# Squares two steps deep, token placement moved between steps, and the tile table by TensorE, in the intake of a two-layer recurrent and expert kernel

### Which function is being tuned?

```python
def reference(...):
    x = L0_attn_x                                   # (32, 256, 128)
    xn = layernorm(x)
    s = L0_attn_ref(xn, ...)                        # k, v, r projections, wkv scan, output projection
    g = silu(L0_ffn_ref(xn, ...))
    x = x + s * g
    xn = layernorm(x)
    s = L1_attn_ref(xn, ...)                        # 16 heads of 8, all tokens of a sequence
    g = silu(L1_ffn_ref(xn, ...))                   # 4 of 16 routed heads of 64
    return x + s * g

def L0_ffn_ref(x, scale, centroids, up_w, down_w):
    xn = rms_norm(x, scale)
    ids = argmin(nx(xn) + ny(centroids) - 2 * xn @ centroids.T, axis=-1)   # nx, ny: squared norms
    out = 0
    for e in range(8):
        a, g = split(xn @ up_w[e], 2)
        y = (a * silu(g)) @ down_w[e]
        out = where(ids == e, y, out)
    return out + x
```

### What was edited?

The squares of four sequences lie in one buffer, and there are two such buffers instead of a ring of four single ones; ScalarE waits only for the norms of two steps ago, and VectorE sums the norms of a step in one go once all four squares are there. The first three quarters are placed at the head of the next step (3, 5, 7), behind its norms, instead of at the end of steps 2, 4 and 6. The last quarter is routed at the head of step 8, ranked by TensorE early in that step, and placed where it was. The tile table's comparison of 72 tiles with 32 ends, which VectorE did on 2,304 columns, is done with the ends on 32 partitions and 72 columns; TensorE sums it over the partitions with one matrix product in step 9, with weight 1, and 1 - 8 for the last expert of each quarter, and VectorE casts the sums.

```diff
@@ -189,7 +189,7 @@
         LAGD = 1
         TAKE = 22
         OPEN = NT // NCH + NE
-        assert NST * NCH * NE == 9 * HID and NST % TPS == 0 and END + 3 >= B + 6
+        assert NST % TPS == 0 and END + 3 >= B + 6
 
         XN = rows[:, :].rearrange("p (t r) -> p t r", t=NT)
         up = [sb(f"up{i}", [P, 2 * HID]) for i in range(NUP)]
@@ -221,7 +221,7 @@
         RR = sb("RR", [P, 2, NT])
         nmr = sb("nmr", [P, NT])
         rsq = sb("rrms_sq", [P, NT])
-        sq = [sb(f"xn_sq{i}", [P, TB, D]) for i in range(NQ)]
+        sq = two("xn_sq", [P, NQ * TB, D])
         nd = sb("nd", [P, CH, NE])
         best = sb("best", [P, CH])
         takes = sb("takes", [P, CH, NE])
@@ -239,9 +239,10 @@
         fresh = sb("fresh_row", [P, NE])
         step_ = sb("next_minus_fresh", [P, NE])
         work = sb("expert_work", [P, 9 * HID])
-        past = work[:, :].rearrange("p (t b) -> p t b", b=NCH * NE)
-        te_f = sb("te_f", [P, NST])
-        done = sb("chunks_done", [P, NST])
+        end_c = sb("tile_ends_col", [NCH * NE, NCH * NE])
+        end_of = sb("tile_end_of", [NCH * NE, 1])
+        ended = sb("ended", [NCH * NE, NST])
+        weight = sb("end_weight", [NCH * NE, P])
         tile_expert = sb("tile_expert", [P, NST], i32)
 
         xs_t = [sb(f"xs_t{i}", [P, TPS, ROW]) for i in range(NXS)]
@@ -286,6 +287,8 @@
         s_cnt = sem("ranks_in_psum")
         s_slot = sem("slots_ready")
         s_scat = sem("tokens_scattered")
+        s_end = sem("tile_ends_compared")
+        s_te = sem("tile_experts_in_psum")
         s_tab = sem("tile_table_ready")
         s_upl = [sem(f"up_loaded{i}") for i in range(NUP)]
         s_xs = [sem(f"xs_loaded{i}") for i in range(2)]
@@ -620,6 +623,12 @@
                 dve.scalar_tensor_tensor(nsc2[:, :], nsc2[:, :], -1.0, nsc2[:, :], ALU.mult, ALU.mult)
                 dve.tensor_scalar(cT2[:, :], cT[:, :], scale_c[:, 0:1], 2.0, ALU.mult, ALU.mult)
 
+                last_of_chunk = ident[0:NCH * NE, 0:NCH * NE].rearrange("p (c e) -> p c e", e=NE)[:, :, NE - 1]
+                dve.tensor_reduce(end_of[:, :], last_of_chunk, AX.X, ALU.add).then_inc(s_end, 1)
+                dve.wait_ge(s_end, 1)
+                dve.tensor_scalar(weight[:, :], end_of[:, 0:1].broadcast_to([NCH * NE, P]), -float(NE), 1.0, ALU.mult, ALU.add)\
+                   .then_inc(s_end, 1)
+
                 dve.tensor_scalar(w_out[:, :], w0[:, 3, :], 0.25, None, ALU.mult)
                 dve.tensor_scalar(ommix[:, :], cols[:, 2:5], -1.0, 1.0, ALU.mult, ALU.add)
                 dve.tensor_tensor(cTsq[:, :], cT[:, :], cT[:, :], ALU.mult).then_inc(s_setv, 1)
@@ -629,12 +638,12 @@
                     last = dve.tensor_scalar(wmix[:, 1, j, :], w0[:, j, :], ommix[:, j:j + 1], None, ALU.mult)
                 last.then_inc(s_setv, 1)
 
-            def norms(b):
-                c, at = b // (CH // TB), b % (CH // TB)
-                dve.wait_ge(s_sq, b + 1)
-                for j in range(TB):
-                    last = dve.scalar_tensor_tensor(sq[b % NQ][:, j, :], sq[b % NQ][:, j, :], 1.0, nsc2[:, :], ALU.mult, ALU.mult,
-                                                    accum_out=nx[c % 2][:, TB * at + j:TB * at + j + 1])
+            def norms(n):
+                c, at = n // (CH // (NQ * TB)), NQ * TB * (n % (CH // (NQ * TB)))
+                dve.wait_ge(s_sq, NQ * (n + 1))
+                for j in range(NQ * TB):
+                    last = dve.scalar_tensor_tensor(sq[n % 2][:, j, :], sq[n % 2][:, j, :], 1.0, nsc2[:, :], ALU.mult, ALU.mult,
+                                                    accum_out=nx[c % 2][:, at + j:at + j + 1])
                 last.then_inc(s_nx, 1)
 
             full = [P, CH, NE]
@@ -642,7 +651,7 @@
             def route(c):
 
                 dve.wait_ge(s_dist, (c + 1) * CH // TB)
-                dve.wait_ge(s_nx, (c + 1) * CH // TB)
+                dve.wait_ge(s_nx, (c + 1) * CH // (NQ * TB))
                 if c == 0:
                     dve.wait_ge(s_ny, 1)
                     dve.tensor_copy(nny[:, :], psP[:, 0:NE]).then_inc(s_setv, 1)
@@ -708,17 +717,20 @@
                 ch(dve.scalar_tensor_tensor(free[:, :], new[:, :], float(P), free[:, :], ALU.mult, ALU.add))
                 ch(dve.tensor_tensor(free[:, :], free[:, :], taken, ALU.subtract))
 
+            def compare_ends():
+
+                k = NCH * NE
+                dve.wait_ge(s_end, 2)
+                dve.tensor_tensor(end_c[:, :], ends[0:k, :, :].rearrange("p c e -> p (c e)"), ident[0:k, 0:k], ALU.mult).then_inc(s_end, 1)
+                dve.wait_ge(s_end, 3)
+                dve.tensor_reduce(end_of[:, :], end_c[:, :], AX.X, ALU.add).then_inc(s_end, 1)
+                dve.wait_ge(s_end, 4)
+                dve.tensor_scalar(ended[:, :], iota_t[0:k, :], end_of[:, 0:1], None, ALU.is_ge).then_inc(s_end, 1)
+
             def table():
 
-                tc = sc
-                wide = [P, NST, NCH * NE]
-                tc(dve.tensor_tensor(past, iota_t[:, :].unsqueeze(2).broadcast_to(wide),
-                                     ends[:, :, :].rearrange("p c e -> p (c e)").unsqueeze(1).broadcast_to(wide), ALU.is_ge))
-                tc(dve.tensor_reduce(te_f[:, :], past, AX.X, ALU.add))
-                tc(dve.tensor_reduce(done[:, :], past.rearrange("p t (c e) -> p t c e", e=NE)[:, :, :, NE - 1],
-                                     AX.X, ALU.add))
-                tc(dve.scalar_tensor_tensor(te_f[:, :], done[:, :], -float(NE), te_f[:, :], ALU.mult, ALU.add))
-                dve.tensor_copy(tile_expert[:, :], te_f[:, :]).then_inc(s_tab, 1)
+                dve.wait_ge(s_te, 1)
+                dve.tensor_copy(tile_expert[:, :], psP[:, 0:NST]).then_inc(s_tab, 1)
 
             def exponents(t, q):
                 dve.wait_ge(s_kvp, 2 * t + 1)
@@ -808,24 +820,29 @@
                     bias_rest(int(s == FIRST + 6))
 
                 if 0 < s <= B // NQ:
-                    for b in range(NQ * s - NQ, NQ * s):
-                        norms(b)
+                    norms(s - 1)
+                if s in (3, 5, 7):
+                    place(s // 2 - 1)
+                if s == 8:
+                    route(s // 2 - 1)
                 if runs(e[0]):
                     exponents(*e)
                 if s in (0, 1):
                     statistics(2 + s)
+                if s == 9:
+                    table()
                 if runs(w[0]):
                     quotient(*w)
                 if s in (0, 1):
                     factors(2 + s)
-                if s in (2, 4, 6, 8):
+                if s in (2, 4, 6):
                     route(s // 2 - 1)
                 if runs(m[0]):
                     sums(*m)
-                if s in (2, 4, 6, 8):
+                if s == 8:
                     place(s // 2 - 1)
                 if s == 8:
-                    table()
+                    compare_ends()
                 if group(s, 1) is not None:
                     experts(group(s, 1))
                 if runs(m[0]):
@@ -856,8 +873,10 @@
 
             def square(b):
                 act.wait_ge(s_xn, b + 1)
-                after(act, s_nx, b - NQ + 1)
-                act.activation(sq[b % NQ][:, :, :], XN[:, TB * b:TB * b + TB, 0:D], ACT.Square).then_inc(s_sq, 1)
+                if b % NQ == 0:
+                    after(act, s_nx, b // NQ - 1)
+                at = TB * (b % NQ)
+                act.activation(sq[b // NQ % 2][:, at:at + TB, :], XN[:, TB * b:TB * b + TB, 0:D], ACT.Square).then_inc(s_sq, 1)
 
             def keys_values(t, q):
                 act.wait_ge(s_kvp, 2 * t + 2)
@@ -1076,8 +1095,13 @@
                 take(0)
                 if runs(r[0]):
                     receptance(*r)
+                if s == 8:
+                    ranks(s // 2 - 1)
                 if group(s, 2) is not None:
                     outer(group(s, 2))
+                if s == 9:
+                    pe.wait_ge(s_end, 5)
+                    pe.matmul(psP[:, 0:NST], weight[:, :], ended[:, :], start=True, stop=True).then_inc(s_te, 1)
                 if runs(w[0]):
                     out_projection(*w)
                 take(1)
```

### What does the profiler show before the change?

The page is one execution under the profiler, slowest core; times in us unless marked ns, Lnnn a source line. Parts: engine busy times, 40 slices in busy tenths (PEclk is TensorE's granted clock), DMA queues, the critical chain, the costliest instruction groups (busy, mean ns, idle before and its releaser), DMA issues.

```text
span 1102.9 us, 28968 instructions
## 1 busy us (share of the span) xinstructions
PE 978.7 (89%) x9146; PEld 681.3 (62%) x9146; DVE 926.9 (84%) x2016; ACT 814.8 (74%) x1984; POOL 721.8 (65%) x1035
## 2 busy tenths in 40 slices
PE   2576537999998589999999999999999999999996
PEld 2455427999997356666666666666666666666653
DVE  6769997999998479888888888888888888888782
ACT  2456425877775358888888888888888888888884
POOL 4476777778888466666676667666766676666431
PEclk9766668999999679999999999999999999999998
DMA  9511115555553433233323332333333333333310
GB/s 256 126 37 40 40 37 146 166 163 160 164 155 113 99 80 97 77 85 94 95 77 86 99 89 76 92 95 88 77 98 87 88 79 97 96 78 76 91 42 17
DMA packets 157438, 106.42 MB, mean 96 GB/s; under 512 B 72745, under 2 KB 137449, under 8 KB 157161
## 3 DMA queue, kind: packets, MB, share of 16 engines
q1 hardware_dynamic: 153192, 96.05, 33.4%
q0 software_dynamic: 4096, 8.53, 2.6%
HBM read 72.95 MB, written 31.47 MB: 95 GB/s over the span
## 4 chain that ended last, share of the span: by engine, by line
PE 59%; issue 4%; POOL 2%; DVE 1%; SPq 1%; DMA 0%; ACT 0%; POOLq 0%
PE PS L1973 10%; PE PS L1928 6%; PE PS L2021 6%; PE PS L1950 6%; PE PS L2076 5%; PE PS L2051 5%; PE PS L2094 5%; PE PS L2036 4%; PE PS L1906 3%; PE PS L2104 3%; PE PS L1989 2%; PE PS L2008 2%; PE PS L1894 1%; DVE bm L1599 1%; PE PS L2102 1%
## 5 line engine op out<-in xcount | busy, mean ns | idle before, releaser
L1599 DVE TENSOR_REDUCE bm<-PS 128x16 f32<-128x1024 f32 x256 | 311.6, 1217 | 74.2 <-PE PS L1928 72.7
L1818 ACT ACTIVATE PT<-PS 128x1024 f32<-128x1024 f32 x256 | 261.7, 1024 | 59.7 <-PE PS L1950 59.6
L1483 POOL TENSOR_TENSOR Pr<-Pr,linv 128x512 f32<-128x512 f32 x128 | 131.7, 1040 | 65.1 <-DVE linv L1626 63.3
L1973 PE MATMUL PS<-PT,rows 128*32 128x256 f32 x2048 | 136.4, 384 | 0.1
L1791 ACT ACTIVATE Pr<-PS,nmf 128x256 f32<-128x256 f32 x256 | 117.0, 470 | 4.6 <-DVE nmf L1619 4.6
L1928 PE MATMUL PS<-KS,QS 48*128 48x256 bf16 x1024 | 101.3, 276 | 7.7 <-DVE bm L1599 5.3
L1950 PE MATMUL PS<-QS,KS 51*128 51x256 bf16 x1024 | 99.6, 272 | 3.4 <-ACT PT L1818 1.6
L474 POOL DMA_INDIRECT xs_dram<-rows,slot x64 | 65.6, 1025 | 38.8 <-DVEq L703 21.1
L1008 PE MATMUL PS<-S,wmix 128*128 128x256 f32 x192 | 69.0, 446 | 19.3 <-DVE diff L731 18.3
L1973 PEld LDWEIGHTS PS<-PT,rows 128*32 128x32 f32 x2048 | 57.2, 109 | 46.3 <-issue 18.3
L1619 DVE TENSOR_REDUCE nmf<-PS 128x4 f32<-128x1024 f32 x64 | 78.0, 1219 | 7.8 <-PE PS L2051 7.8
(11 more groups left out here) (251 smaller groups left out, 2473.0 us busy)
## 6 DMA issues: line engine op xcount, KB each, us to landing
up<-in_up_w SPq DMA_DIRECT2D x72, 256.0 KB, 3.2
wsel<-in_qkv_w SPq DMA_DIRECT2D x128, 96.0 KB, 2.5
parts_dram<-parts SPq DMA_DIRECT2D x32, 384.0 KB, 2.6
QS<-parts_dram SPq DMA_DIRECT2D x64, 96.0 KB
KS<-parts_dram SPq DMA_DIRECT2D x64, 96.0 KB
xs_dram<-zero_t SPq DMA_DIRECT2D x1, 4752.0 KB, 26.6
xs_t<-xs_dram SPq DMA_DIRECT2D x24, 198.0 KB, 2.8
ys_dram<-ys_t SPq DMA_DIRECT2D x24, 192.0 KB
```

The costliest lines, as they stand in the source:

```text
L1483: pool.tensor_tensor(Pr[i][:, qt, :, :], Pr[i][:, qt, :, :], linv[:, i, qt, :].unsqueeze(2).broadcast_to([P, 2, SEQ]), ALU.mult).then_inc( ...
L1599: dve.tensor_reduce(bm[:, i // 2, :, 2 * (i % 2):2 * (i % 2) + 2, :].rearrange("p q r b -> p r q b"), bS.rearrange("p (r q b k) -> p r q b ...
L1818: act.activation(PT[i % 4][:, :, :], shifted_bank(t, i).rearrange("p (r k) -> p r k", r=2), ACT.Exp).then_inc(s_exp, 1)
L1973: last = pe.matmul(b_values_out[u][j * VC:(j + 1) * VC, 0:SEQ], V2[t % NQ][:, kt, :, :].rearrange("p h c -> p (h c)")[:, at:at + VC], PT[( ...
```

### How fast was the old version?

| | |
|---|---|
| median of 3 runs | 1105.07 us (1103.41 to 1105.41) |
| the profiled execution | 1104.67 us, span 1102.9 us |
| busy over the span | TensorE 89%, VectorE 84%, ScalarE 74%, GpSimd 65% |
| 60 to 90 us | TensorE 19.36, VectorE 21.00, ScalarE 16.43, GpSimd 22.17 us of 30 |
| 90 to 120 us | 19.63, 28.48, 16.85, 20.79 us |
| 120 to 150 us | 10.79, 28.34, 8.13, 21.00 us |
| 150 to 180 us | 17.91, 24.69, 11.77, 21.94 us |
| 210 to 240 us | 29.57, 29.06, 23.79, 21.99 us |

### What did the forecast say?

VectorE was taken to bound the kernel up to the last slots, then GpSimd's sixteen scatters. Gains of 1.4 + 1 = 2.4 us took 1105.1 to 1102.7 us, range 1098.5 to 1106.0.

### Did it help?

The edit hardly moved the run time (-0.25%).

The changed kernel takes 1101.43 us (median of 16 runs, 1099.81 to 1103.73), the kernel before 1103.87 us in the same number of runs: 2.4 us less. Fifteen runs of the kernel before took 1101.68 to 1107.52 us; one, of 1277.53 us, is a slow run that the ratio leaves out. The ratio is 0.9975, with a 95% interval from 0.9966 to 0.9984, so the gain lies between 1.8 and 3.8 us. The profiled execution took 1101.48 us, its span 1099.7 us.

A forecast was written before the change was run, and what follows sets the result against it.

The forecast's parts named there:

- 1.4 us at the scatters: Behind the last slots: the scatter of 2.42 us beside the wide comparison, against 0.95 for a quiet one, gains about 1.4 us.
- 1 us in the intake: VectorE before the last slots: ranks' waits go, about 6 us of waits come back, so slots come about 1 us earlier.
- VectorE's 5 us beside the scatters: VectorE's steps 8 and 9: removing the table's wide operations, 2.56 + 2.55 us, shortens them about 5 us, mostly becoming waiting.
- The waits of the intake: VectorE before the last slots: waits for ranks, 1.94 + 5.07 us, go; waits for four squares, about 6 us, come back.
- VectorE's own work unchanged: VectorE ahead of the last slots: its work stays the same under the new order.
- what the first load gains reaches the end: From the first expert tokens on: experts run at full engines, so the first load's gain should reach the kernel's end.

### Why the prediction came out right, and which step missed

Predicted were 1102.7 us, a fall of 2.4 us; measured were 1101.43 us, a fall of 2.4 us by the medians and of 1.8 to 3.8 us by the interval of the ratio. The predicted time is 1.3 us higher because it started from 1105.1 us, the median of three runs; sixteen runs of the kernel before gave 1103.87 us. The fall itself came out in part by luck: of its two terms, 1.4 us at the scatters and 1 us in the intake, the first is a sum of parts that were not foreseen, and the second has a step that missed.

**The main cause.** The largest part that is shown is the tile table's. Its comparison on 2,304 columns took two operands from SBUF and stood beside the last quarter's sixteen scatters, which set when the experts can start. The scatter beside it took 2.42 us, and without it 1.20. The way from the last slots (the row numbers of that quarter's tokens) to the end of the sixteen scatters falls from 25.34 to 24.00 us. This is steady: in four profiles with the old table, of two orders of the intake, it is 25.34 to 25.36 us, and in two with the new table 24.00 and 24.01. That the comparison did it, and not VectorE's time, is shown by putting 2.55 us of VectorE work back into the changed kernel at the same place. The comparison of two operands brought the 2.42 us scatter back, the way became 25.68 us, and the kernel took 1103.08 us. A reduction of one operand left the scatter at 0.96 us and the way at 24.06 us, and the kernel took 1101.76 us. The difference of 1.3 us has a wide margin, about 0.1 to 2.6 us. With the table's change alone, in the old order of the intake, the way was 24.01 us and the kernel took 1102.54 us against 1103.35, 0 to 2.1 us less by the interval.

The prediction put the gain at one scatter, which would fall by 1.4 us; the way became 1.34 us shorter, but not by that scatter alone. The scatter fell by 1.22 us only; in the trace VectorE's next instructions on two operands now stand beside it. The fifteen others took 15.40 us in place of 14.70, 0.70 more. The gap between the eighth and the ninth scatter, in which GpSimd does two multiplications for the time-mix, fell from 2.97 to 2.14 us, 0.83 less. The multiplications are, in the first two rows before and in the last two after:

```profile
152.41 1.03 POOL L486 TENSOR_TENSOR rwkv<-num,den 128x256 f32<-128x256 f32 x1 [0.18 <-DVE num L753]
153.40 1.64 POOL L480 TENSOR_TENSOR ev<-ex,values 128x512 f32<-128x512 f32 x1
...
151.59 0.73 POOL L489 TENSOR_TENSOR rwkv<-num,den 128x256 f32<-128x256 f32 x1
152.27 1.26 POOL L483 TENSOR_TENSOR ev<-ex,values 128x512 f32<-128x512 f32 x1
```

So the size of this term agreed by two shifts that nearly cancel. In the rows both go with which VectorE instructions stand beside which of GpSimd's, now that VectorE is earlier; no run tried them apart.

The Trainium skill, "SBUF — State Buffer", section "Who interferes with whom", says that a VectorE instruction with two inputs in SBUF contends with a GpSimd instruction that reads SBUF, and that a reduction never contends on trn2. The trace agrees: 2.42 us beside the comparison, 0.96 us beside the reduction. The same section tells of a probe in which a two-operand operation did not stall a DMA issued by GpSimd; here the indirect scatter, which takes its rows' numbers from SBUF, was stalled, and the measurement decides.

**VectorE's 5 us beside the scatters.** The prediction let the two wide operations' 5 us become waiting, worth nothing beyond the one scatter. VectorE's next work behind the table began 5.6 us earlier (141.72 against 147.33), and VectorE later waited 5.29 us for GpSimd. With the 2.55 us reduction put back the way was 24.06 against 24.00 us, so about half of that time was worth nothing that shows; by the parts above it still moves which instructions are held up.

**The waits of the intake: the step that missed.** The prediction let 7.0 us of waits for ranks go and about 6 us of waits for squares come back, with VectorE's own work unchanged, and so brought the slots 1 us earlier. In four profiles of the old order the waits for ranks were 7.0 to 9.1 us, and they went. The waits for squares rose from 4.3 or 4.4 to 12.3 to 12.9 us, so some 8 us came back and not 6; in the profile after, 2.7 us of another wait, of the routing, came on top, which is at most 0.6 us in the other profiles. All waits of VectorE up to the last slots were thus 0.3 us longer on average, not 1 us shorter. Nor was the work unchanged. VectorE's norms, 19.0 or 19.1 us in the old order, took 14.3: in the old order some stood where GpSimd multiplies two tiles from SBUF, and one norm then took 2.6 us instead of 0.28. In the new order no norm was held up, but other instructions were (one of the placement took 1.84 us instead of 0.17), and VectorE's work other than the norms became 3.9 us longer on average.

The sum of these is 0.5 us: from the third quarter's factors (28.4 to 28.8 us) to the last slots VectorE needed 111.3 to 112.6 us in four profiles of the old order and 110.6 to 111.7 us in four of the new one, a mean of 0.5 us less. Two profiles of the unchanged kernel differ by more than that (111.3 and 112.6), so an earlier slot is not shown. What is shown for the intake is a time: with the new order of the intake and the old table the kernel took 1102.37 us against 1103.35, 0.3 to 2.3 us less by the interval. So the term of 1 us fits that time, while its waits and its unchanged work were both wrong.

**Whether what the first load gains reaches the end.** The prediction said that it should. The two first profiles look like it: 2.8 us at the first expert tokens, 2.8 us at the start of layer 1, 3.2 us at the end of the span. But a second profile of the unchanged kernel had its first tokens at 170.61 us, 0.02 us from the first, started layer 1 0.84 us later (361.52 against 360.68) and ended 2.7 us later (1105.6 against 1102.9). A pair of profiles cannot show this step. The times bear it out only roughly, by the 1.3 us between the comparison and the reduction put back.

**What the two first profiles overstate.** 1.4 of those 2.8 us were a slow load (4.02 against 2.64 us) beside an instruction fetch of 16 KB. In a second profile of the kernel before the fetch came 6 us earlier and the load took 2.77 us, so this was chance, and not the change.

**Left open.** 1.3 us on the way to the first load is shown for the table, and 0.3 to 2.3 us in time for the new order of the intake; together that is 1.6 to 3.6 us, beside the measured 1.8 to 3.8. Where the intake's gain is made was not located: the runs of one kernel spread over 2.7 to 5.9 us.

### What carries over to other kernels?

- Beside a chain of GpSimd work that sets the end, look at the form of VectorE's operations and not only at their length: with 2.56 us of a two-operand comparison put back the way to the last scatter's end was 25.68 us, with 2.55 us of a one-operand reduction 24.06, and without either 24.00.
- When an order of work is changed, the waits that vanish in the trace are not the sum; list also the instructions that are longer than their like (a norm of 2.6 us among norms of 0.28), ask who ran beside them, and look where such delays go: here the norms lost 4.7 us and the instructions that took their place beside GpSimd gained 3.9.
- A difference between two profiles of 2.8 us out of 1100 may hold 1.4 us of chance; a second profile of the unchanged kernel tells.

### What had not been expected of the hardware

In every profile TensorE's granted clock was at 0.50 (1.2 GHz) when the first expert tokens came, after a stretch in which TensorE did little (it was busy 1.22 us of the 8 from 160 to 168 us in the changed kernel, and 1.22 of the 8 from 162 to 170 us in the kernel before), and it rose to 1.00 (2.4 GHz) at different distances from its restart. Windows of TensorE (stretch, its length, busy time, instructions, granted clock, DMA share, GB/s) of the changed kernel, where it restarted at 168.86 us:

```profile
172.00:174.00 2.00, 2.00 (x15) 0.87 0.41 110
174.00:176.00 2.00, 2.00 (x18) 1.00 0.72 215
```

and with the table's change alone, where it restarted at 168.97 us:

```profile
172.00:174.00 2.00, 2.00 (x9) 0.50 0.44 130
174.00:176.00 2.00, 2.00 (x16) 0.80 0.51 146
```

The first 24 expert products took 2.84 us in the one and 3.67 us in the other, and the following steps kept a difference of about 1.1 us from kernels that had their first tokens 0.1 us apart (167.82 and 167.93 us). Chance alone gives nearly as much: in two profiles of the unchanged kernel, with first tokens at 170.59 and 170.61 us, the first 24 expert products took 2.84 and 3.56 us, and layer 1 started 0.84 us apart. The windows of the two, where TensorE restarted at 171.63 and at 171.65 us:

```profile
174.00:176.00 2.00, 2.00 (x9) 0.64 0.19 49
...
174.00:176.00 2.00, 2.00 (x7) 0.50 0.69 233
```
